# Two orders changed on one core: the last quarters of the first two batches of the output product, and the group's diagonal read ahead of the last decay product

## The chip, the cores and the metric

The program runs on one core of a Trainium2 chip. The metric is device microseconds of one execution: lower is better. The time before is the median of three runs, 1655.9 us (1655.17 to 1656.36).

## What is computed

One decoder layer, post-norm, over 8 sequences of 128 tokens with 512 channels. The change lies in its first part, a state-space mixer (Mamba-2 like) with 128 heads of 64 channels in 8 groups:

```
proj = einsum('bsd,ed->bse', x, in_proj_w)          # gate | hs,B,C | dt
hBC  = silu(causal_conv4(hs,B,C) + conv_b)
L    = exp(segsum(dt * A))                          # decay, lower triangle
Y    = einsum('bzlhn,bzshn,bhzls,bzshp->bzlhp', C, B, L, hs * dt)  + hs * D
g    = Y * silu(gate)
gg   = g.reshape(b, s, 8, 1024)                     # groups of 16 heads
gg   = gg * rsqrt(mean(gg * gg, -1) + 1e-5)
x    = layernorm(x + (gg * norm_w) @ out_proj_w.T)
...                                                  # cross-attention, gated FFN, two more layernorms
```

Two things of this matter here. The output product (the last line but one) adds up over all 8192 channels, and the root mean square of a group is a factor per token, so that the kernel may multiply a group's output product by it afterwards. The mean of squares of a group is a sum over its 1024 channels.

## The kernel before

**Tiles and steps.** The 8192 channels are 64 tiles of 128 (two heads each), 8 tiles to a group (TPG = 8), and the program runs 72 steps: in each group one step for its B and C, then one for each tile t. A step's projections for the next tile run on TensorE (PE) in three single-pass products for each k: two `heads` and two `gates` calls of 12 matmuls each (`project`, lines 252 to 258). All 1024 tokens are handled as two halves of 512 (four batches each), and banks of PSUM come in pairs: `ps_hs`, `ps_gate`, `ps_dec`, `ps_y`.

**One tile.** ScalarE (ACT) and VectorE (DVE) make the causal convolution and its silu; GpSimd (POOL) makes the differences of the decay's running sums (lines 380 to 394: `affine_select` at L384, an add at L394) for the next tile, in two halves; ACT takes their exponential, and DVE multiplies it by the products of C and B: `decay(t, q)`, line 797 to 801, four quarters q, each 128x512, which it counts in `m_ok`. PE multiplies these by the scaled inputs in `outputs(t, 0)` and `outputs(t, 1)` (lines 1186 to 1200), 32 small matmuls in all: the first half needs quarters 0 and 1, the second quarters 2 and 3 (`m_ok` at 4t+2 and 4t+4). Behind them stand the transposes of the next tile (L1183). DVE then forms g, ACT rounds it into `g_hi`, and DVE writes the rest into `g_lo` (`g_low`, lines 814 to 820, counted in `g_lo_ok`).

**The output product.** Every four tiles (TPH = 4), `group_products(t)` (lines 1234 to 1249) multiplies their g by the weights of the output: for each batch b four quarters n (the four tiles), each of three matmuls (`out_products`, L1205 to L1207), 96 matmuls in all. A batch uses the bank `ps_hs[b % 2]`. The last quarter (n = 3) waits for `g_lo_ok`, since it is of the tile just made. DVE moves each finished batch into `g_acc` (`keep_products`, lines 862 to 879: L877 copies, L879 adds) when `o_ps` tells that it is done, and counts that in `gacc_ok`; the batch after the next waits for it, since it writes the same bank. In the first half of a group DVE also adds the group before, scaled, into `acc` between two copies (L777). `group_products` is called 15 times: 8 times in the middle of a group (the first one without the addition at L777, as there is no group before), and 7 times at its end.

**The mean of squares.** At a group's end POOL splits the sum of squares into two parts (lines 411 to 418), and in the first tile's step of the next group (t % 8 = 0, 7 times) PE multiplies them by ones: `square_sums` (lines 1209 to 1217), four matmuls into both banks `ps_y`, so that each row of a 128x128 block holds the same sums. DVE's `group_variance` (lines 850 to 860) takes the diagonal of each of the eight blocks into a column of `rstd_g` (L855, counted in `ss_diag`, four blocks from each bank), and one instruction over these eight columns (L859) divides and adds epsilon, counted in `rstd_v`. `outputs(t, 0)` of that step overwrites the bank, so PE waits for `rstd_v` ahead of it (L1317).

**Order.** Each engine runs its instructions in the order in which its block of the program has them; the order of a step is written by hand there: PE's at lines 1276 to 1323, DVE's at 881 to 938, ACT's at 594 to 653, POOL's at 430 to 454. DMAs are issued by SyncE.

Of the kernel before, what the change touches and what calls it, by code (L numbers as in the profile page):

```python
# [30 lines left out]
BATCH = 8  # L31
# [5 lines left out]
HB = HALF // SEQ  # L37
# [4 lines left out]
TPG = TILES // GROUPS  # L42
TPH = 4
# [33 lines left out]
def build(nc, x_nat, x_t, w_in, conv_w, conv_b, dt_bias, a_log, d_skip, norm_w, w_out, ctx_nat, ctx_t, attn_mask,  # L77
# [4 lines left out]
    with ctx:  # L82
# [10 lines left out]
        ps_hs = [bank("ps_hs0"), bank("ps_hs1")]  # L93
# [132 lines left out]
        def need(eng, semaphore, value):  # L226

            if value > 0:
                eng.wait_ge(semaphore, value)
# [515 lines left out]
        def _(dve):  # L745
# [51 lines left out]
            def decay(t, q):  # L797

                dve.wait_ge(S["exp_ok"], 4 * t + q + 1)
                v.tensor_tensor(flat(m_sb[:, q]), ps_dec[q % 2][:, :], flat(half(cb, q // 2)), ALU.mult)\  # L800
                    .then_inc(S["m_ok"], 1)
# [48 lines left out]
            def group_variance(g):  # L850

                dve.wait_ge(S["ss_ps"], g)
                for b in range(BATCH):
                    cols = slice(b % HB * SEQ, (b % HB + 1) * SEQ)
                    v.tensor_tensor_reduce(out=sq_tmp[:, b // HB, cols], in0=ps_y[b // HB][:, cols], in1=ident[:, :],  # L855
                                           scale=1.0, scalar=0.0, op0=ALU.mult, op1=ALU.add,
                                           accum_out=rstd_g[:, b:b + 1]).then_inc(S["ss_diag"], 1)
                dve.wait_ge(S["ss_diag"], BATCH * g)
                v.tensor_scalar(rstd_g[:, :], rstd_g[:, :], 1.0 / (TPG * P), EPS, ALU.mult, ALU.add)\  # L859
                    .then_inc(S["rstd_v"], 1)  # L860
# [20 lines left out]
            for s in range(STEPS):  # L881
                more = s + 1 < STEPS
                if holds_bc(s):
                    g = s // PER
                    t = tile_at(s - 1)
                    if s:
                        combine(t, 0)
                        combine(t, 1)
                    taps(s + 1, 0, 0)
                    if s:  # L890
                        g_low(t, 0)
                    taps(s + 1, 0, 1)
                    if s:
                        g_low(t, 1)
                        keep_products(t)
                    keep_cb(g, 0)
                    keep_cb(g, 1)
                    continue
                t = tile_at(s)
                inner = t % TPG > 0  # L900
                if not more:
                    combine(t - 1, 0)
                    decay(t, 0)
                    combine(t - 1, 1)
                elif inner:
                    combine(t - 1, 0)
                    combine(t - 1, 1)
                else:
                    dve.wait_ge(S["cb_sb"], 2 * (t // TPG) + 2)
                if more and t:  # L910
                    decay(t, 0)
                scale_dt(t, 0)
                if not more:
                    decay(t, 1)
                    g_low(t - 1, 0)
                    scale_dt(t, 1)
                    decay(t, 2)
                    g_low(t - 1, 1)
                    decay(t, 3)
                    continue  # L920
                scale_dt(t, 1)
                if t == 0:
                    decay(t, 0)
                decay(t, 1)
                taps(s + 1, 0, 0)
                decay(t, 2)
                taps(s + 1, 0, 1)
                decay(t, 3)
                if t and not inner:
                    group_variance(t // TPG)  # L930
                if inner:
                    g_low(t - 1, 0)
                    g_low(t - 1, 1)
                if holds_bc(s + 1):
                    taps(s + 1, 1, 0)
                    taps(s + 1, 1, 1)
                if inner and t % TPH == 0:
                    keep_products(t - 1)
# [129 lines left out]
            for i in range(CHUNKS + 3):  # L1068
# [7 lines left out]
                if i % 2 == 0 and i >= 8:  # L1076
                    n = (i - 8) // 2
# [61 lines left out]
        def _(pe):  # L1139
# [46 lines left out]
            def outputs(t, bh):  # L1186

                pe.wait_ge(S["m_ok"], 4 * t + 2 * bh + 2)
                if t == TILES - 1:
                    pe.wait_ge(S["xdt_ok"], 2 * t + bh + 1)  # L1190
                    pe.wait_ge(S["g_lo_ok"], 2 * t - 1 + bh)
                elif bh == 0:
                    pe.wait_ge(S["xdt_ok"], 2 * t + 2)
                    need(pe, S["g_lo_ok"], 2 * t)
                for b in range(HB):
                    for e in range(2):
                        mm = pe.matmul(ps_y[bh][e * HD:(e + 1) * HD, b * SEQ:(b + 1) * SEQ],  # L1197
                                       xdt[:, bh * HB + b, e * HD:(e + 1) * HD], m_sb[:, 2 * bh + e, b, :],
                                       start=True, stop=True)
                mm.then_inc(S["y_ps"], 1)  # L1200

            def out_products(b, j, ps):

                cols = slice(b * SEQ, (b + 1) * SEQ)
                pe.matmul(ps, g_hi[:, j, cols], wo_hi[:, j, :], start=(j == 0), stop=False)  # L1205
                pe.matmul(ps, g_hi[:, j, cols], wo_lo[:, j, :], start=False, stop=False)  # L1206
                return pe.matmul(ps, g_lo[:, j, cols], wo_hi[:, j, :], start=False, stop=(j == TPH - 1))  # L1207
# [26 lines left out]
            def group_products(t):  # L1234

                done = BATCH * (t // TPH)
                pe.wait_ge(S["wo_lo_ok"], t + 1)
                for b in range(2):
                    for n in range(TPH - 1):
                        out_products(b, n, ps_hs[b][:, :])  # L1240
                for b in range(BATCH):
                    ps = ps_hs[b % 2][:, :]
                    if b % HB == 0:
                        pe.wait_ge(S["g_lo_ok"], 2 * t + 1 + b // HB)
                    if b >= 2:
                        pe.wait_ge(S["gacc_ok"], done + b - 1)
                        for n in range(TPH - 1):
                            out_products(b, n, ps)
                    out_products(b, TPH - 1, ps).then_inc(S["o_ps"], 1)

            def last_products(batches, ns):
# [24 lines left out]
            for s in range(STEPS):  # L1276
                more = s + 1 < STEPS
                t = tile_at(s)
                if more:
                    pe.wait_ge(S["w_lo_ok"], s + 2)  # L1280
                    free_hs(s)
                    kept = t if holds_bc(s) or t % TPG == 0 else t - 1
                    need(pe, S["gacc_ok"], BATCH * (kept // TPH))
                    heads(s + 1, 0)
                    if s == 0:
                        pe.wait_ge(S["tap"], 6)
                    heads(s + 1, 1)
                    if s == 0:
                        pe.wait_ge(S["ident_ok"], 1)
                        pe.wait_ge(S["dt_act"], 5)  # L1290
                        pe.wait_ge(S["dt_dve"], 5)
                        turn_all(dt_v, "dt_tr")
                        cb_products(s)
                    if t and t % TPG == 0 and not holds_bc(s):
                        square_sums(t // TPG - 1)
                    free_gate(s, 0)
                    gates(s + 1, 0)
                    if s == 0:
                        pe.wait_ge(S["dt_tok_ok"], 2)
                        pe.wait_ge(S["dt_dve"], 15)  # L1300
                        turn_all(dt_w, "cum_tr")
                    free_gate(s, 1)
                    gates(s + 1, 1)
                if holds_bc(s):
                    if s:
                        free_hs(s + 1)
                        group_products(tile_at(s - 1))
                        cb_products(s)
                    transposes(s + 1)
                    continue  # L1310
                if t % TPG == TPH:
                    free_hs(s + 1)
                    group_products(t - 1)
                if t == 0:
                    pe.wait_ge(S["neg_cum_ok"], 2)
                elif t % TPG == 0:
                    pe.wait_ge(S["rstd_v"], t // TPG)  # L1317
                if not more:
                    break
                outputs(t, 0)  # L1320
                outputs(t, 1)
                if not holds_bc(s + 1):
                    transposes(s + 1)
# [199 lines left out]
```

## Time and profile before

| what | value |
| --- | --- |
| median of three runs | 1655.9 us (1655.17 to 1656.36) |
| the profiled execution's own time | 1657.49 us |
| its span, first to last instruction | 1655.7 us |
| PE matmuls busy | 1620.0 us, 98% |
| DVE / ACT / POOL busy | 72% / 57% / 58% |
| mean granted TensorE clock | 0.994 |

The span is what the profile's rows cover; the profiled execution's own time has 1.8 us around it and is 1.6 us above the median of the runs. A PE row's duration is longer than the distance to the next one, as matmuls are pipelined: distances of starts tell where PE lost time, not the busy share. A row's "idle before" names what released the wait. PEld is PE's loading of weights, which runs beside the matmuls.

### The profile page before, as it was taken

What the parts mean: (1) busy time and instruction counts of PE and PEld (TensorE: products, weight loads), DVE (VectorE), ACT (ScalarE), POOL (GpSimd) and SP (SyncE); (2) the same over time, 40 slices, a digit from 0 to 9 for tenths busy, and PEclk for the clock granted to TensorE, in tenths of its full rate; (3) what the DMA queues carried; (4) which work ended last, traced back from release to release, by engine and by line L of the source; (5) the groups of instructions that cost most, each with busy time, mean ns of one, the idle gap of its engine ahead of it and who ended that gap; (6) DMA issues with size and microseconds to landing.
All of it is one profiled execution on the core that took longest, in us unless ns stands there. A gap on an engine that the chain in (4) does not pass through costs nothing.

```text
span 1655.7 us, 25594 instructions
## 1 busy us (share of the span) xinstructions
PE 1620.0 (98%) x9120; PEld 1273.1 (77%) x9120; DVE 1194.6 (72%) x2366; ACT 950.9 (57%) x1584; POOL 963.0 (58%) x727
## 2 busy tenths in 40 slices
PE   9999999999999999999999999999999998889998
PEld 7788888888888888888888888888888885444646
DVE  7767687767876786768686868586858679996433
ACT  6765376546744583558364837383738365995231
POOL 2977487657856694659474948494938563331000
PEclk9999999999999999999999999999999999999999
DMA  5432133213422241224131423141314172000000
GB/s 195 150 102 86 49 112 125 77 58 102 134 65 70 89 134 58 89 87 132 51 102 59 134 75 103 48 143 58 123 45 134 57 106 107 1 20 20 13 14 26
DMA packets 76547, 138.85 MB, mean 84 GB/s; under 512 B 6786, under 2 KB 13954, under 8 KB 76164
## 3 DMA queue, kind: packets, MB, share of 16 engines
q1 hardware_dynamic: 76420, 137.21, 26.2%
q8 instruction: 73, 1.20, 0.3%
q14 instruction: 54, 0.44, 0.1%
HBM read 134.55 MB, written 2.63 MB: 83 GB/s over the span
## 4 chain that ended last, share of the span: by engine, by line
PE 87%; DVE 9%; issue 1%; ACT 1%; DMA 1%; POOL 0%; SPq 0%; DVEq 0%; ACTq 0%; POOLq 0%
PE ps_hs L248 7%; PE ps_hs L250 7%; PE ps_hs L249 7%; PE ps_y L1197 7%; PE ps_gate L249 7%; PE ps_gate L248 7%; PE ps_gate L250 7%; PE ps_hs L1205 7%; PE ps_hs L1207 6%; PE ps_hs L1206 6%; PE ps_gate L1183 4%; PE ps_y L1483 3%; PE ps_hs L1445 3%; PE ps_dec L1445 3%; DVE conv L765 2%; DVE pr L1030 2%
## 5 line engine op out<-in xcount | busy, mean ns | idle before, releaser
L765 DVE SCALAR_TENSOR_TENSOR conv<-ps_hs,cw,conv 128x508 f32<-128x508 f32 (+2 forms) x432 | 320.3, 742 | 31.4 <-ACT conv L530 20.2
L394 POOL TENSOR_TENSOR cum_bc<-cum_bc,neg_cum 128x1024 f32<-128x1024 f32 x128 | 247.5, 1934 | 10.8 <-DMA cum_bc<-cum_scratch 0.2
L248 PE MATMUL ps_hs<-x_hi,w_hi 128*128 128x512 f32 x576 | 231.6, 402 | 0.0
L250 PE MATMUL ps_hs<-x_hi,w_lo 128*128 128x512 f32 x576 | 225.3, 391 | 0.0
L249 PE MATMUL ps_hs<-x_lo,w_hi 128*128 128x512 f32 x576 | 224.5, 390 | 0.0
L248 PE MATMUL ps_gate<-x_hi,w_hi 128*128 128x512 f32 x576 | 224.5, 390 | 0.0
L249 PE MATMUL ps_gate<-x_lo,w_hi 128*128 128x512 f32 x576 | 224.4, 390 | 0.0
L250 PE MATMUL ps_gate<-x_hi,w_lo 128*128 128x512 f32 x576 | 224.4, 390 | 0.0
L1205 PE MATMUL ps_hs<-wo_hi,g_hi 128*128 128x512 f32 x488 | 192.6, 395 | 1.9 <-DVE g_acc L877 1.1
L1206 PE MATMUL ps_hs<-wo_lo,g_hi 128*128 128x512 f32 x488 | 190.7, 391 | 0.0
L1207 PE MATMUL ps_hs<-wo_hi,g_lo 128*128 128x512 f32 x488 | 190.6, 391 | 0.0
L800 DVE TENSOR_TENSOR m_sb<-ps_dec,cb 128x512 f32<-128x512 f32 x256 | 174.3, 681 | 12.4 <-ACT ps_dec L563 12.2
L568 ACT ACTIVATE g_hi<-ps_y 128x512 fp32r<-128x512 f32 x128 | 75.3, 588 | 182.5 <-DVE ps_y L812 182.3
L367 POOL TENSOR_TENSOR w_lo<-w_raw,w_hi 128x1024 fp32r<-128x1024 f32 (+1 forms) x72 | 172.2, 2392 | 8.2 <-ACT w_hi L494 2.5
L563 ACT ACT_TABLE_LOAD x64 | 82.1, 1283 | 163.1 <-DVE cb L772 162.0
L563 ACT ACTIVATE ps_dec<-cum_bc 128x512 f32<-128x512 f32 x256 | 149.4, 600 | 36.0 <-DVE m_sb L800 29.8
L384 POOL TENSOR_SCALAR_AFFINE_SELECT cum_bc<-cum_bc 128x1024 f32<-128x1024 f32 x128 | 139.8, 1092 | 36.9 <-DMA cum_bc<-cum_scratch 35.9
L530 ACT ACTIVATE conv<-ps_hs,cbias,cw 128x512 f32<-128x512 f32 x144 | 112.6, 782 | 65.4 <-PE ps_hs L250 65.2
L406 POOL TENSOR_TENSOR sq_acc<-sq_acc,sq_tmp 128x512 f32<-128x512 f32 x110 | 140.6, 1296 | 10.1 <-ACT sq_tmp L571 10.1
L808 DVE SCALAR_TENSOR_TENSOR ps_y<-hs,d_col,ps_y 128x512 f32<-128x512 f32 x128 | 96.0, 750 | 67.5 <-PE ps_y L1197 67.5
L1197 PEld LDWEIGHTS ps_y<-m_sb,xdt 128*64 128x64 f32 x2048 | 110.5, 137 | 27.5 <-issue 20.6
L451 POOL CAST wo_hi<-wo_sc 128x512 fp32r<-128x512 f32 x64 | 39.1, 610 | 158.7 <-PE ps_hs L1207 158.7
(172 smaller groups left out, 3330.8 us busy)
## 6 DMA issues: line engine op xcount, KB each, us to landing
cum_bc<-cum_scratch SPq DMA_DIRECT2D x128, 512.0 KB, 4.1
w_raw<-w_in SPq DMA_DIRECT2D x145, 256.0 KB, 4.6
wo_raw<-w_out SPq DMA_DIRECT2D x64, 256.0 KB, 4.9
g_acc<-x_t SPq DMA_DIRECT2D x4, 512.0 KB, 5.6
acc<-x_nat SPq DMA_DIRECT2D x1, 2048.0 KB, 10.0
k_rep<-ctx_t SPq DMA_DIRECT2D x8, 256.0 KB, 12.6
out<-y_out SPq DMA_DIRECT2D x8, 256.0 KB, 2.0
wg_sb<-w_gate SPq DMA_DIRECT2D x1, 1792.0 KB, 16.9
```

The costliest lines, as they stand in the source:

```text
L248: eng.matmul(ps, whi, xhi, start=(k == 0), stop=False)
L249: eng.matmul(ps, whi, xlo, start=False, stop=False)
L250: return eng.matmul(ps, wlo, xhi, start=False, stop=(k == n - 1))
L367: return gp.tensor_tensor(w_lo[slot][:, subs], w_raw[slot][:, subs], w_hi[slot][:, subs].bitcast(F32), ALU.subtract)
L394: gp.tensor_tensor(part, part, start.broadcast_to([P, 2, HB, SEQ]), ALU.add).then_inc(S["bc_ok"], 1)
L563: sc.activation(ps_dec[e][:, :], cum_bc[bh][:, e, :], ACT.Exp).then_inc(S["exp_ok"], 1)
L765: v.scalar_tensor_tensor(out=dst, in0=src, scalar=cw[:, at, TAPS - 1 - n:TAPS - n], in1=dst, op0=ALU.mult, op1=ALU.add).then_inc(S["tap"], 1)
L800: v.tensor_tensor(flat(m_sb[:, q]), ps_dec[q % 2][:, :], flat(half(cb, q // 2)), ALU.mult)\
L1197: mm = pe.matmul(ps_y[bh][e * HD:(e + 1) * HD, b * SEQ:(b + 1) * SEQ], xdt[:, bh * HB + b, e * HD:(e + 1) * HD], m_sb[:, 2 * bh + e, b, :] ...
L1205: pe.matmul(ps, g_hi[:, j, cols], wo_hi[:, j, :], start=(j == 0), stop=False)
L1206: pe.matmul(ps, g_hi[:, j, cols], wo_lo[:, j, :], start=False, stop=False)
L1207: return pe.matmul(ps, g_lo[:, j, cols], wo_hi[:, j, :], start=False, stop=(j == TPH - 1))
```

## The change

In `group_products` the last quarter of batch 0 now stands before the last two quarters of batch 1. The wait for `g_lo_ok` of the first half stands before that. In PE's queue the first 24 matmuls are, before: batch 0 quarters 0 to 2, batch 1 quarters 0 to 2, wait, batch 0 quarter 3, batch 1 quarter 3; after: batch 0 quarters 0 to 2, batch 1 quarters 0 and 1, wait, batch 0 quarter 3, batch 1 quarters 2 and 3. From batch 2 on nothing differs.

In the steps with t % 8 = 0 (t > 0), DVE runs `group_variance` ahead of `decay(t, 3)`, and PE's one wait for `rstd_v` is replaced by a wait in each half of `outputs`: for the four diagonals of the bank that this half overwrites. The count is the same: 8 diagonals for each group.

```diff
@@ DVE, a tile's step
                 taps(s + 1, 0, 1)
-                decay(t, 3)
                 if t and not inner:
                     group_variance(t // TPG)
+                decay(t, 3)
                 if inner:
@@ PE, outputs(t, bh)
                     need(pe, S["g_lo_ok"], 2 * t)
+                if t and t % TPG == 0:
+                    pe.wait_ge(S["ss_diag"], BATCH * (t // TPG - 1) + HB * (bh + 1))
                 for b in range(HB):
@@ PE, group_products(t)
                 pe.wait_ge(S["wo_lo_ok"], t + 1)
-                for b in range(2):
+                for n in range(TPH - 1):
+                    out_products(0, n, ps_hs[0][:, :])
+                for n in range(TPH - 2):
+                    out_products(1, n, ps_hs[1][:, :])
+                pe.wait_ge(S["g_lo_ok"], 2 * t + 1)
+                out_products(0, TPH - 1, ps_hs[0][:, :]).then_inc(S["o_ps"], 1)
+                out_products(1, TPH - 2, ps_hs[1][:, :])
+                out_products(1, TPH - 1, ps_hs[1][:, :]).then_inc(S["o_ps"], 1)
+                for b in range(2, BATCH):
+                    ps = ps_hs[b % 2][:, :]
+                    if b == HB:
+                        pe.wait_ge(S["g_lo_ok"], 2 * t + 2)
+                    pe.wait_ge(S["gacc_ok"], done + b - 1)
                     for n in range(TPH - 1):
-                        out_products(b, n, ps_hs[b][:, :])
-                for b in range(BATCH):
-                    ps = ps_hs[b % 2][:, :]
-                    if b % HB == 0:
-                        pe.wait_ge(S["g_lo_ok"], 2 * t + 1 + b // HB)
-                    if b >= 2:
-                        pe.wait_ge(S["gacc_ok"], done + b - 1)
-                        for n in range(TPH - 1):
-                            out_products(b, n, ps)
+                        out_products(b, n, ps)
                     out_products(b, TPH - 1, ps).then_inc(S["o_ps"], 1)
@@ PE, a tile's step
                 if t == 0:
                     pe.wait_ge(S["neg_cum_ok"], 2)
-                elif t % TPG == 0:
-                    pe.wait_ge(S["rstd_v"], t // TPG)
```

## Rows read from the trace of the kernel before

**Rows 1.** The profile's page: busy time by engine, and the chain that ended last.

```profile
PE 1620.0 (98%) x9120; PEld 1273.1 (77%) x9120; DVE 1194.6 (72%) x2366; ACT 950.9 (57%) x1584; POOL 963.0 (58%) x727
...
PE 87%; DVE 9%; issue 1%; ACT 1%; DMA 1%; POOL 0%; SPq 0%; DVEq 0%; ACTq 0%; POOLq 0%
```

**Rows 2.** Waits, first 1346 us: waiting engine and line, releaser: us, times, longest.

```profile
PEld ps_y L1197 <- issue: 19.9, 56, 0.5
...
PEld ps_y L1197 <- DVE rstd_g L859: 4.8, 7, 1.3
PEld ps_hs L1205 <- DVE g_acc L877: 4.6, 8, 0.6
PEld ps_hs L1205 <- DVE g_acc L879: 3.7, 7, 0.5
```

**Rows 3.** Timeline of PE in the first output product: start, duration, instruction.

```profile
114.30 0.39 PE L1205 MATMUL ps_hs<-wo_hi,g_hi 128*128 128x512 f32 x1
...
114.75 0.39 PE L1207 MATMUL ps_hs<-wo_hi,g_lo 128*128 128x512 f32 x1
...
115.43 0.39 PE L1207 MATMUL ps_hs<-wo_hi,g_lo 128*128 128x512 f32 x1
115.92 0.50 PE L1205 MATMUL ps_hs<-wo_hi,g_hi 128*128 128x512 f32 x1
116.26 0.40 PE L1206 MATMUL ps_hs<-wo_lo,g_hi 128*128 128x512 f32 x1
```

**Rows 4.** Timeline of DVE around that product.

```profile
108.75 1.28 DVE L819 TENSOR_TENSOR g_lo<-ps_y,g_hi 128x512 fp32r<-128x512 f32 x2
115.18 1.49 DVE L877 COPY g_acc<-ps_hs 128x512 f32<-128x512 f32 x2 [5.15 <-PE ps_hs L1207]
```

**Rows 5.** Timeline of DVE around the third output product, with the group's addition.

```profile
279.12 1.09 DVE L777 SCALAR_TENSOR_TENSOR acc<-g_acc,rstd_g,acc 128x512 f32<-128x512 f32 x1
284.19 0.69 DVE L877 COPY g_acc<-ps_hs 128x512 f32<-128x512 f32 x1 [3.97 <-PE ps_hs L1207]
```

**Rows 6.** Timeline of PE in that third output product.

```profile
284.39 0.39 PE L1207 MATMUL ps_hs<-wo_hi,g_lo 128*128 128x512 f32 x1
284.94 0.50 PE L1205 MATMUL ps_hs<-wo_hi,g_hi 128*128 128x512 f32 x1 [0.16 <-DVE g_acc L877]
```

**Rows 7.** Timeline of PE, third step of a group's first tile.

```profile
562.61 1.97 PE L1197 MATMUL ps_y<-m_sb,xdt 128*64 128x128 f32 x32 [0.85 <-DVE rstd_g L859]
564.51 0.66 PE L1183 MATMUL ps_gate<-ident,hs 128*128 128x128 f32 x4
```

**Rows 8.** Timeline of DVE in that step.

```profile
558.55 0.68 DVE L800 TENSOR_TENSOR m_sb<-ps_dec,cb 128x512 f32<-128x512 f32 x1
...
560.95 1.61 DVE L859 TENSOR_SCALAR rstd_g<-rstd_g 128x8 f32<-128x8 f32 x1
```

**Rows 9.** Timeline of POOL in that step.

```profile
559.44 1.09 POOL L384 TENSOR_SCALAR_AFFINE_SELECT cum_bc<-cum_bc 128x1024 f32<-128x1024 f32 x1 [0.82 <-DMA cum_bc<-cum_scratch]
560.62 1.91 POOL L394 TENSOR_TENSOR cum_bc<-cum_bc,neg_cum 128x1024 f32<-128x1024 f32 x1
...
563.16 1.27 POOL L453 TENSOR_TENSOR wo_lo<-wo_sc,wo_hi 128x512 fp32r<-128x512 f32 x1
```

**Rows 10.** L859 alone in windows: stretch, length, DVE busy; the sum is of seven.

```profile
560.00:563.00 3.00, 1.61 (x1) 1.00 0.02 7
730.00:733.00 3.00, 1.23 (x1) 1.00 0.00 1
...
1069.00:1072.00 3.00, 1.07 (x1) 1.00 0.00 0
...
sum 21.00, DVE 7.12; mean DVE 1.02
```

**Rows 11.** Timeline of POOL while L777 of rows 5 ran.

```profile
278.59 1.09 POOL L384 TENSOR_SCALAR_AFFINE_SELECT cum_bc<-cum_bc 128x1024 f32<-128x1024 f32 x1
279.76 2.23 POOL L394 TENSOR_TENSOR cum_bc<-cum_bc,neg_cum 128x1024 f32<-128x1024 f32 x1
```

## The prediction, before any result

> **What bounds the kernel now.** I read the page first. PE's matmuls are busy 98% of the span and make 87% of the chain that ended last [rows 1], so time can only be won where PE's next matmul starts late. The waits of PE come next, since a busy row of a pipelined engine hides short gaps. In the first 1346 us, all of the mixer but its end, three groups are what this change touches: weight loads of the small output matmuls (L1197) released by the variance (L859), 7 times, and those of the output product (L1205) released by DVE's move out of the bank, 8 times by the copy and 7 by the add [rows 2]. Then the timeline shows where a start is late.
>
> In the output product the matmuls start every 0.23 us (114.75 to 115.43 is three of them) until batch 2 begins: 115.92 comes 0.49 after 115.43, and the next matmul, 116.26, comes 0.34 later [rows 3]. The reader is to see that this is the only break in 96 matmuls, and that its releaser is DVE's move of batch 0. In the variance's step the 32 small matmuls began only at 562.61, just behind the end of L859 at 560.95 + 1.61 = 562.56 [rows 7, 8]. L859 works on eight columns, yet takes 1.61. It ends 0.03 behind the end of POOL's L394, 560.62 + 1.91 = 562.53 [rows 9]; so it does in all seven places. It is held by POOL.
>
> **The output product, cost.** Nothing is added: 24 matmuls stand in another order, with the same loads and the same number of waits. Batch 0 used to end with the matmul that starts at 114.75; DVE's move started 0.43 later, at 115.18 [rows 3, 4]. In the new order three matmuls of batch 1 that stood ahead of it stand behind it, so batch 0 ends 3 x 0.227 = 0.68 earlier and batch 1 where it did. The delay that batch 2 sees now is 0.49 - 0.23 = 0.26 plus 0.34 - 0.23 = 0.11 for the restart, 0.37 in all. There are 8 products with a break of 0.49 and 7 with 0.55, all of these 7 in the middle of a group, where DVE also adds the group before: 284.39 to 284.94 [rows 6]; their sum is 0.32 + 0.11 = 0.43. That makes 8 x 0.37 + 7 x 0.43 = **6.0 us**. The other end is the weight loads' idle time, 4.6 + 3.7 = 8.3 us [rows 2], which counts the little that any load idles too; I take 6.0, as the starts of matmuls are what adds up to the span.
>
> Does all of the break go? The tighter kind decides. The move starts at 284.19 now, would start at 283.51, lasts 0.69 [rows 5], and with the 0.06 to PE (284.88 to 284.94) the bank is free at 284.26. Batch 2's weights could be wanted at the start of the matmul before, 284.39 at the earliest [rows 6]: 0.13 to spare. So yes, barely, and half of it remaining is a rival below.
>
> The wait that moves is the one for `g_lo`, three matmuls earlier. Before, it stood ahead of 114.30 and cost nothing; it will stand at 113.62. `g_lo` was complete at 108.75 + 1.28 = 110.03 [rows 3, 4]: 3.6 us early. At the groups' ends DVE's order gives a like margin. Queued behind it on PE is the whole product; with that margin nothing waits, so I cost it at nothing. DVE is idle for 5.15 us before the first move [rows 4], so an earlier `o_ps` is taken at once; POOL and the weight DMAs count `o_ps` and `gacc_ok` at the product's end, and follow PE.
>
> **The variance's step, cost.** Seven weight loads idled 4.8 us where 56 others idled 19.9, 0.36 each [rows 2]: 4.8 - 7 x 0.36 = **2.3 us** are lost here. L859 takes 7.12 us in the seven places [rows 10], so a place loses what L859 takes over (7.12 - 2.3) / 7 = 0.69: the third 0.92, the fourth 0.54, the sixth 0.38, four others 0.5 together.
>
> PE no longer waits for L859 but for diagonals. `group_variance` takes the place of `decay(t, 3)`, so it comes at most 0.68 earlier [rows 8]; its last diagonal is over before L859 starts, at 560.95 - 0.68 = 560.27 here, 2.3 us before the matmuls start. The diagonal waits cost nothing. What is late next is `decay(t, 3)`: it now stands behind L859 on DVE, and the second 16 matmuls need it. If L859 still ends with L394, at T, this product ends at T + 0.68 and PE sees it 0.05 later: T + 0.73. Now the second half starts at T + 0.05 and half of 564.51 - 562.61 = 1.90 behind [rows 7], T + 1.00. So with POOL in the way a place gains at most 0.27, whatever it lost: the third gives up 0.65, the fourth 0.27, the sixth 0.11, in all 1.03, and 2.3 - 1.0 = 1.3 us are left. By L859's place alone, without POOL, all 2.3 would go.
>
> In the third place L859 would be ready at 560.27 to 560.35, while POOL still runs L384 to 560.53, before L394 starts at 560.62 [rows 9]. The nearest row for that is L777: it began at 279.12 inside an L384 that ended at 279.68, took 1.09, and the L394 behind that L384 took 2.23 instead of 1.91 [rows 5, 9, 11]: DVE's waiting instruction got in between. So I give the third place its whole 0.92: 1.3 + 0.65 = **1.9 us**. The ends are 2.3 (held nowhere) and 0.8 (held everywhere, and each of four late second halves pays a restart of 0.11 as in rows 3). The Trainium skill, SBUF — State Buffer, section Who interferes with whom, speaks against this move: it says that VectorE and GpSimd share one pair of ports under an exclusive lock, that a `tensor_scalar` in a two-port mode takes it, and that whichever starts first keeps it for its whole instruction. The seven ends at L394's end agree with it; by it the late `decay` follows a blocked instruction, and part two is 1.3 to 1.9 instead of 2.3.
>
> Nothing else waits for `decay(t, 3)` soon: ACT's next use of that bank is a step later. L859's own reader, ACT's root, comes in the next step too, and the earlier diagonals do not wait for PE's sums: these stand ahead of 24 gate matmuls, 24 x 0.23 = 5.5 us, so they are over by 561.69 - 5.5 = 556.2 (561.69 is where the small matmuls could start), and DVE gets to them at 558.55 [rows 8].
>
> **Sum.** 6.0 + 1.9 = 7.9 us off the profiled execution's own 1657.49, 1649.6. That execution is 1.6 above the median of the runs, so against 1655.9 it is **1648.0**.
>
> **Rivals.**
> - *The move comes too late for half the break.* The spare 0.13 is small. If the end of batch 0 reaches DVE 0.3 later than now, as its matmuls stand between another bank's, about half of 6.0 stays: 3.0 + 1.9 = 4.9, 1651.0. For: the margin. Against: in the first kind the spare is larger, and PE signals other batches at the same distance.
> - *Given back.* PE arrives 0.4 earlier and some producer that does not follow PE (a DMA, POOL's splitting of weights) is late at the next wait: no change, 1655.9. Against: in the 1346 us PE's waits on these are absent from the largest groups, and POOL is 58% busy [rows 1].
> - *Slower: L859 loses its turn.* In its new place L859 waits longer. If POOL's next instructions, L451 and L453, pass it as well, it ends with L453 at 563.16 + 1.27 = 564.43 [rows 9] instead of 562.56, `decay(t, 3)` ends 0.68 later, and the second half starts at 565.2 instead of 563.56: 1.6 us in each of seven places, 11.4 less the first part's 6.0, 5.4 slower: 1661.3. It decides when L859 is passed over at L394's end. Against: at that end it has won seven times out of seven.
> - *The change does not do what it says*, as `g_lo` is late at its earlier place: it would have to slip by over 3.6 us; no row comes near, and I give it no chance of its own.
>
> **Numbers.** The forecast has 0.75; half the break 0.09; given back 0.11; slower 0.05. A difference of about 0.2%, 3.3 us, is what a measurement of this kernel can tell from none. Forecast and half break are faster: 0.84; given back is the same: 0.11; slower 0.05. The forecast's own range is 1647.0 (2.3 for part two, the runs' lower spread of 0.7) to 1649.6 (0.8, and the spread of 0.5). The range must reach the half break with that spread, 1651.6, and below the upper ends, 8.3 + 2.3: 1645.3. It leaves out given back and slower, 0.16.
>
> **What would show it.** In the changed profile the 24th to 25th matmul of each product would stand 0.23 apart, and the waits on `g_acc` be gone: if 0.3 or more stays, the first step is wrong, and a wait on `g_lo` there would be a new one. The small matmuls of the seven steps would start without a wait for L859; L859 would still end with L394 in six places; in the fourth and sixth a wait for L800 of 0.1 to 0.3 would stand in the middle of the 32. A wait for a diagonal (L855) would prove my order of DVE wrong. If the breaks go and the time stays, something downstream took it back.

## The result, and the profile after

Six runs of the changed kernel gave a median of 1650.0 us (1647.3 to 1651.8), six of the kernel before 1656.0 (1655.2 to 1658.0). The ratio is 0.9954, 95% interval 0.9944 to 0.9964: 7.6 us less, 6.0 to 9.3. The profiled execution took 1650.30 against 1657.49, and its span is 1648.6 against 1655.7: 7.1 less. The forecast was 7.9 less, 1648.0. One execution of `again_2` below ran at a mean granted TensorE clock of 0.65 and took 2316.64 us; it stands in no figure here.

PE's share of the chain that ended last rose from 87% to 90%, as the page of the changed kernel shows:

```profile
PE 1612.6 (98%) x9120; PEld 1271.4 (77%) x9120; DVE 1197.8 (73%) x2366; ACT 950.9 (58%) x1584; POOL 962.6 (58%) x727
...
PE 90%; DVE 6%; issue 1%; ACT 1%; DMA 1%; POOL 0%; SPq 0%; DVEq 0%; POOLq 0%; ACTq 0%
```

The waits of the changed kernel in its first 1346 us: three of the four lines of [rows 2] are gone, and the small matmuls (L1199 here) wait on `issue` alone, 63 times where it was 56, but for three waits on `decay`'s L800, one of them 2.4 us, at the first tile, where there was one before too.

```profile
PEld ps_y L1199 <- issue: 22.9, 63, 0.5
...
PEld ps_y L1199 <- DVE m_sb L800: 2.9, 3, 2.4
```

**The output product.** Timeline of PE in the first one (answers to [rows 3]): the last matmul of batch 0, the last of batch 1, and the first two of batch 2.

```profile
115.22 0.39 PE L1209 MATMUL ps_hs<-wo_hi,g_lo 128*128 128x512 f32 x1
...
116.58 0.39 PE L1209 MATMUL ps_hs<-wo_hi,g_lo 128*128 128x512 f32 x1
116.81 0.39 PE L1207 MATMUL ps_hs<-wo_hi,g_hi 128*128 128x512 f32 x1
117.04 0.39 PE L1208 MATMUL ps_hs<-wo_lo,g_hi 128*128 128x512 f32 x1
```

Timeline of DVE there (answers to [rows 4]): `g_lo`, the moves of batches 0 and 1.

```profile
109.90 1.28 DVE L819 TENSOR_TENSOR g_lo<-ps_y,g_hi 128x512 fp32r<-128x512 f32 x2
115.65 0.69 DVE L877 COPY g_acc<-ps_hs 128x512 f32<-128x512 f32 x1 [4.47 <-PE ps_hs L1209]
117.01 0.69 DVE L877 COPY g_acc<-ps_hs 128x512 f32<-128x512 f32 x1 [0.67 <-PE ps_hs L1209]
```

The move still starts 0.43 behind its matmul (115.22 to 115.65) and ends at 116.34, 0.24 ahead of the start of batch 1's last. Batch 2 starts 0.23 behind that one. In the tighter kind, with the group's addition, the third product's move ends at 284.52, 0.19 ahead of the start of batch 1's last at 284.70. No distance above 0.23 is left in any of the 15 products: 96 matmuls take 21.53 us from the first start to the last, where they took 21.93 to 21.99.

**The variance's step.** Timelines of PE, of its weight loads and of DVE and POOL, all of the third place (answer to [rows 7 to 9]):

```profile
559.98 0.39 PE L250 MATMUL ps_gate<-x_hi,w_lo 128*128 128x512 f32 x1
560.30 2.15 PE L1199 MATMUL ps_y<-m_sb,xdt 128*64 128x128 f32 x32
562.38 0.98 PE L1183 MATMUL ps_gate<-ident,hs 128*128 128x128 f32 x7
```
```profile
560.30 0.85 PEld L1199 LDWEIGHTS ps_y<-m_sb,xdt 128*64 128x64 f32 x16 [0.35 <-issue]
561.35 0.85 PEld L1199 LDWEIGHTS ps_y<-m_sb,xdt 128*64 128x64 f32 x16 [0.20 <-DVE m_sb L800]
```
```profile
558.96 1.75 DVE L859 TENSOR_SCALAR rstd_g<-rstd_g 128x8 f32<-128x8 f32 x1
560.62 0.68 DVE L800 TENSOR_TENSOR m_sb<-ps_dec,cb 128x512 f32<-128x512 f32 x1
```
```profile
557.59 1.09 POOL L384 TENSOR_SCALAR_AFFINE_SELECT cum_bc<-cum_bc 128x1024 f32<-128x1024 f32 x1 [0.67 <-DMA cum_bc<-cum_scratch]
558.76 1.91 POOL L394 TENSOR_TENSOR cum_bc<-cum_bc,neg_cum 128x1024 f32<-128x1024 f32 x1
```

The small matmuls start 0.32 behind the last gate matmul, so they no longer wait. L859 is longer than before, 1.75 us, and still ends with L394: 560.71 and 560.67. `decay(t, 3)` follows it, ends at 561.30, and the second 16 weight loads start at 561.35, 0.20 late. Only here is a second half that late; the first place shows 0.03.

**Where the time went.** The first matmul of the first and of the fifteenth output product, in the timeline of PE of the kernel before and of the changed one:

```profile
110.22 0.39 PE L1205 MATMUL ps_hs<-wo_hi,g_hi 128*128 128x512 f32 x1
...
1294.55 0.39 PE L1205 MATMUL ps_hs<-wo_hi,g_hi 128*128 128x512 f32 x1
```
```profile
111.37 0.39 PE L1207 MATMUL ps_hs<-wo_hi,g_hi 128*128 128x512 f32 x1
...
1288.28 0.39 PE L1207 MATMUL ps_hs<-wo_hi,g_hi 128*128 128x512 f32 x1
```

Between them lie 1184.33 and 1176.91 us: 7.42 less. The same distance is the yardstick of all experiments below, since the ends of an execution vary: the first product started between 109.9 and 113.0 in the profiles here, as PE waits at the start for the split of x (in this pair 1.15 us later), and from the fifteenth product's start to the end lie 359.1 to 361.1 us. The granted clock was 1.00 throughout this stretch in every one of them. The sum of distances between starts of PE in that stretch, kind by kind: 5.94 less within the 14 output products, 2.29 less at the seven starts that waited for L859, 0.21 more in late second halves, and 0.55 more at the starts of the small matmuls one step behind the variance's; 0.05 is spread over the others. The 0.55 is not in the forecast.

### The profile page after: what moved, and what is told of

The parts are those of the page before. It is cut to its first block, busy times and chain, and to the rows that moved or that the text cites. A ratio compares the mean times of both kernels' runs of the same rounds, so it can differ in the third digit from the quotient of the medians.

```text
span 1648.6 us, 25601 instructions
## 1 busy us (share of the span) xinstructions
PE 1612.6 (98%) x9120; PEld 1271.4 (77%) x9120; DVE 1197.8 (73%) x2366; ACT 950.9 (58%) x1584; POOL 962.6 (58%) x727
## 4 chain that ended last, share of the span: by engine, by line
PE 90%; DVE 6%; issue 1%; ACT 1%; DMA 1%; POOL 0%; SPq 0%; DVEq 0%; POOLq 0%; ACTq 0%
PE ps_hs L248 8%; PE ps_hs L250 8%; PE ps_hs L249 8%; PE ps_gate L249 8%; PE ps_gate L248 8%; PE ps_gate L250 8%; PE ps_y L1199 7%; PE ps_hs L1207 7%; PE ps_hs L1208 7%; PE ps_hs L1209 7%; PE ps_gate L1183 4%; PE ps_y L1487 3%; PE ps_hs L1449 3%; PE ps_dec L1449 3%; DVE pr L1030 2%
## 5 line engine op out<-in xcount | busy, mean ns | idle before, releaser
L394 POOL TENSOR_TENSOR cum_bc<-cum_bc,neg_cum 128x1024 f32<-128x1024 f32 x128 | 247.5, 1934 | 10.8 <-DMA cum_bc<-cum_scratch 0.2
L800 DVE TENSOR_TENSOR m_sb<-ps_dec,cb 128x512 f32<-128x512 f32 x256 | 174.1, 680 | 13.8 <-ACT ps_dec L563 13.7
L384 POOL TENSOR_SCALAR_AFFINE_SELECT cum_bc<-cum_bc 128x1024 f32<-128x1024 f32 x128 | 140.0, 1094 | 37.8 <-DMA cum_bc<-cum_scratch 37.1
L1199 PEld LDWEIGHTS ps_y<-m_sb,xdt 128*64 128x64 f32 x2048 | 110.6, 137 | 26.2 <-issue 23.2
L1199 PE MATMUL ps_y<-m_sb,xdt 128*64 128x128 f32 x2048 | 126.6, 276 | 2.5 <-DVE m_sb L800 2.2
```

What stands on the lines that cost most here:

```text
L394: gp.tensor_tensor(part, part, start.broadcast_to([P, 2, HB, SEQ]), ALU.add).then_inc(S["bc_ok"], 1)
```

## The experiments

The timed ones stand beside the kernel before in the same comparison. The rows without a ratio are one profiled execution each.

| kernel | ratio to before, 95% | first to fifteenth product, us | against before |
| --- | --- | --- | --- |
| before | | 1184.34 | |
| changed, again | 0.9963 (0.9950 to 0.9975) | 1176.91 | -7.4 |
| changed, again_2 | 0.9950 (0.9937 to 0.9964) | | |
| products_only | 0.9970 (0.9959 to 0.9982) | 1177.27 | -7.1 |
| diagonal_only | 0.9996 (0.9987 to 1.0005) | 1182.81 | -1.5 |
| waits_unmoved | 0.9964 (0.9952 to 0.9977) | 1176.87 | -7.5 |
| behind_4 | | 1179.64 | -4.7 |
| behind_5 | | 1177.16 | -7.2 |
| behind_12 | | 1177.11 | -7.2 |
| add_behind | | 1176.89 | -7.5 |
| root_late | 0.9964 (0.9951 to 0.9978) | 1175.97 | -8.4 |
| root_late_no_scale | 0.9953 (0.9941 to 0.9966) | 1175.95 | -8.4 |

**The parts alone.** First the changed kernel itself, twice.

> The changed kernel itself, as the yardstick of the others on the same chip. Theory (the bank's break of 0.37 to 0.43 us in 15 places and the wait for L859 in 7 places are gone, little is lost elsewhere): 7 to 8.3 us below the kernel before, ratio 0.995 to 0.9958. Rival (the median's difference of 6.0 is the true one, the rest was chance): ratio 0.9964 or more.

> The changed kernel once more, as the yardstick on this chip: small matmuls of the tile behind the group's first tile start 0.46 us behind the last gate matmul instead of 0.32 in five or six of seven groups, 0.6 to 0.8 us together. Both theories: ratio to the kernel before 0.9955 to 0.9965.

Measured 0.9963 and 0.9950, with the first ratio of 0.9954 between them: the intervals take in both theories' times, and the trace decides: 7.43 us less again, with 5.94 in the products. The late starts that `again_2` was to show are read in `again`: 0.38 to 0.47 us in all seven groups.

The order of the product alone, group by group as in the change's third part, DVE and the waits as before:

```diff
@@ against the changed kernel: DVE, a tile's step; PE, outputs and the step
-                if t and not inner:
-                    group_variance(t // TPG)
                 decay(t, 3)
+                if t and not inner:
+                    group_variance(t // TPG)
...
-                if t and t % TPG == 0:
-                    pe.wait_ge(S["ss_diag"], BATCH * (t // TPG - 1) + HB * (bh + 1))
...
+                elif t % TPG == 0:
+                    pe.wait_ge(S["rstd_v"], t // TPG)
```

> The new order of the output product alone; the diagonal as before. Theory: 6.0 us below the kernel before (ratio 0.9964); no break of over 0.25 us between starts in the 15 products; the seven waits of PE for L859 still there, some 2.3 us together. Rival (most of the gain comes from the diagonal): under 3 us, ratio over 0.998.

Measured 0.9970: 5.0 us less, 3.0 to 6.8. All 15 products take 21.53 us, 5.94 less in the stretch. The stretch shows 7.1 less, more than this part explains, because L859 kept PE for less in this execution. The line of L859 (minimum, median, maximum in ns) and who waited for it, in `products_only`:

```profile
L859 DVE TENSOR_SCALAR rstd_g<-rstd_g x7: 276/812/1089, 224.4 to 1233.5; 128x8 f32<-128x8 f32 x7
...
  PEld ps_y L1197: 3.1, 6
```

By the distances of starts these waits were 1.02 us together instead of 2.29: what the second part can win depends on where POOL stands when L859 comes, which differs between executions. Over the seven places L859 takes 9.39 us in one execution of the changed kernel and 7.96 in `again`. Whether the new order of the product also shifts POOL against it is not shown.

The second part alone, `group_products` put back (the lines that the change had put there are left out):

```diff
@@ against the changed kernel: PE, group_products(t)
+                for b in range(2):
+                    for n in range(TPH - 1):
+                        out_products(b, n, ps_hs[b][:, :])
+                for b in range(BATCH):
...
+                    out_products(b, TPH - 1, ps).then_inc(S["o_ps"], 1)
```

> The diagonal ahead of the last decay product and the two waits alone; the output product as before. Theory: 1.3 to 2.3 us below the kernel before (ratio 0.9986 to 0.9992), the 15 breaks of 0.49 and 0.55 between starts all there. Rival (what PE gains there it loses at the next wait): no difference, and a new wait of PE for L800 or another of over 0.2 us in most of the seven places.

The timing shows no difference (0.9987 to 1.0005, which takes in the theory's end of 1.3 us); the stretch is 1.5 us shorter, with the 15 breaks all there. All seven starts are free of L859, 2.29 less, and 0.08 comes back in second halves. The rest comes back elsewhere, where I had expected nothing: the starts behind the last gate matmul, over all 49 of the stretch, gain only 1.61.

**Is the move on DVE needed?** `decay(t, 3)` ahead of the diagonal as it was, PE's waits as changed:

```diff
@@ against the changed kernel: DVE, a tile's step
-                if t and not inner:
-                    group_variance(t // TPG)
                 decay(t, 3)
+                if t and not inner:
+                    group_variance(t // TPG)
```

> The changed kernel with DVE's order as before (decay(t, 3) ahead of the diagonal); PE still waits for the diagonals half by half instead of for L859. Theory (the wait for L859 was the whole loss, and the diagonals are over 0.8 us before PE needs them even in the old order): no wait of PE for L855 or L800 in the seven steps, and a time equal to the changed kernel's or up to 0.3 us below. Rival (the move ahead of the decay is what frees PE): waits of PE for L855 of 0.2 us or more in most of the seven places and 1 to 2 us more than the changed kernel.

As the theory said: none of the seven steps has a wait of PE for L855 or in its second half, and the stretch is that of the changed kernel, 0.04 less. What frees PE is that it waits for the diagonals instead of L859. Moving them ahead of the decay adds nothing, and puts the decay behind L859.

**How far must batch 0 be moved?** Batch 1's second to last quarter was split between its three matmuls, so that four or five of its matmuls stand behind batch 0, or the whole of batch 1 (`out_part` makes those of the three that are named):

```diff
@@ behind_4 (behind_5: parts (0,) ahead, (1, 2) behind)
-                out_products(1, TPH - 2, ps_hs[1][:, :])
+                out_part(1, TPH - 2, ps_hs[1][:, :], (0, 1))
...
+                out_part(1, TPH - 2, ps_hs[1][:, :], (2,))
@@ behind_12
-                for n in range(TPH - 2):
-                    out_products(1, n, ps_hs[1][:, :])
                 pe.wait_ge(S["g_lo_ok"], 2 * t + 1)
                 out_products(0, TPH - 1, ps_hs[0][:, :]).then_inc(S["o_ps"], 1)
-                out_products(1, TPH - 2, ps_hs[1][:, :])
+                for n in range(TPH - 1):
+                    out_products(1, n, ps_hs[1][:, :])
```

> The changed kernel with four of batch 1's matmuls behind batch 0's last quarter instead of six (before: three). Theory (the bank is free 0.227 us earlier for each, and the loss is what it comes after the next start): bank free at 0.26 us behind the last start in products of the first kind and 0.32 in the second, so a start 0.26 to 0.32 us behind and the next some 0.1 late: 15 breaks that cost 0.05 to 0.2 each, 1 to 3 us. Rival (the break vanishes as soon as the matmul itself is not late): no break above 0.25 in the first kind.

> Five matmuls behind. Theory (the weights of the next batch are wanted at the start of the matmul before): the bank is free 0.04 us behind that start in the first kind and 0.1 in the second, so a small loss stays, 0.02 to 0.11 in each of 15 places, under 1.6 us in all. Rival (only the matmul's own start counts): no break at all, starts 0.23 apart throughout.

> Batch 0 whole, then batch 1 whole: twelve matmuls behind, the wait for g_lo six matmuls earlier still (after 9 of 96). Theory: g_lo is 2.2 us early there, the bank was free already, so nothing changes against the changed kernel (within 0.3 us over the 15 products). Rival (part of the break is left in the changed kernel): up to 1 us less. Rival (g_lo becomes a wait): a wait of PE for L819 in the 15 products.

PE's timeline in the first product of `behind_4`:

```profile
115.74 0.39 PE L1209 MATMUL ps_hs<-wo_hi,g_lo 128*128 128x512 f32 x1
116.01 0.50 PE L1207 MATMUL ps_hs<-wo_hi,g_hi 128*128 128x512 f32 x1
116.34 0.39 PE L1208 MATMUL ps_hs<-wo_lo,g_hi 128*128 128x512 f32 x1
```

With four the start is 0.04 late (0.09 in the second kind) and the restart costs 0.10 more, so the rival falls; a product takes 21.70 to 21.77 us, 0.17 or 0.23 too many, 3.0 us over the 15, the upper end of what was expected. With five it is 21.55, 0.02 too many in both kinds, though in the second the move ends 0.04 behind the start of the matmul before. That is the lowest end of what was expected and nearly the rival: the weights' early start costs next to nothing. With twelve it is 21.53 as with six. So six is past the point from which nothing is left, and `g_lo` is no wait even at the earliest place. (The stretch of `behind_12` is 0.2 longer than the changed kernel's, mostly as one late second half cost 0.36 in it.)

**Is L859 held by POOL?** In the seven steps the add of the second half went behind the weights' conversion on POOL:

```diff
@@ POOL, a tile's step
+                late = t > 0 and t % TPG == 0
...
-                        differences(t + 1, bh)
+                        if not (late and bh):
+                            differences(t + 1, bh)
...
+                if late:
+                    differences(t + 1, 1)
```

> The changed kernel with one thing of POOL moved: in the seven steps the second half's add (L394) stands behind the weights' conversion (L451, L453) instead of ahead of it. Theory (L859 is held while POOL runs an instruction and gets in when that ends): L859 ends within 0.05 us of the end of a POOL instruction, now L384 mostly, so it takes 0.6 us or less in most places where it took 1.2 to 1.75. Rival (L859 is slow by itself, or waits for the diagonal columns): it takes 1.2 to 1.75 us as before in most places, whatever POOL runs.

L859 (L863 in this kernel) over all seven, minimum, median and maximum in ns; then POOL's timeline around the first:

```profile
L863 DVE TENSOR_SCALAR rstd_g<-rstd_g x7: 171/172/442, 221.5 to 1230.3; 128x8 f32<-128x8 f32 x7
```
```profile
219.77 1.09 POOL L384 TENSOR_SCALAR_AFFINE_SELECT cum_bc<-cum_bc 128x1024 f32<-128x1024 f32 x1
222.22 0.61 POOL L453 CAST wo_hi<-wo_sc 128x512 fp32r<-128x512 f32 x1 [1.36 <-ACT wo_sc L595]
```

It takes 0.17 us in five of seven places. POOL stands idle there, from 220.86 to 222.22, so L859, which starts at 221.54, meets nothing; that is more than the theory's "ends with L384", and the rival falls. In the other two places (0.31 and 0.44) it does end 0.03 behind L384. What it takes beyond 0.17, up to 1.9 us in other runs, is POOL's.

**What comes back in the next step.** Behind `diagonal_only` a new question stood: where are some 0.6 us of the waits that went? The traces show it one step further. In the tile behind the group's first, the small matmuls start 0.43 or 0.46 behind the last gate matmul in six of seven groups of the changed kernel, where the other tiles have 0.32. In the kernel before they did so in two (0.46 and 0.42; a third had 0.34). PE and DVE in the second group, in the changed kernel's timelines:

```profile
405.71 0.39 PE L250 MATMUL ps_gate<-x_hi,w_lo 128*128 128x512 f32 x1
406.17 1.97 PE L1199 MATMUL ps_y<-m_sb,xdt 128*64 128x128 f32 x32
```
```profile
404.74 1.28 DVE L819 TENSOR_TENSOR g_lo<-ps_y,g_hi 128x512 fp32r<-128x512 f32 x2
```

`g_lo` of the group's first tile is complete at 406.02, just where PE would start (405.71 + 0.32 = 406.03); it starts 0.14 later than that. What else that start needs, the first two quarters of `decay` and the scaled inputs, was ready by 398.90. In the kernel before the same pair of rows reads, for PE:

```profile
406.39 0.39 PE L250 MATMUL ps_gate<-x_hi,w_lo 128*128 128x512 f32 x1
406.72 1.97 PE L1197 MATMUL ps_y<-m_sb,xdt 128*64 128x128 f32 x32
```

What sets `g_lo`'s time is the start of that step on ACT, where the group's root stands ahead of the exponentials (the changed kernel's timeline of ACT):

```profile
392.97 1.28 ACT L576 ACT_TABLE_LOAD   x1
394.26 0.21 ACT L576 ACTIVATE rstd_g<-rstd_g 128x8 f32<-128x8 f32 x1
394.49 1.28 ACT L563 ACT_TABLE_LOAD   x1
395.78 1.12 ACT L563 ACTIVATE ps_dec<-cum_bc 128x512 f32<-128x512 f32 x2
```

Two table loads and the root, 2.8 us, start as the last gate's silu ends, whatever the small matmuls do. While these waited for L859, all PE work behind them was later against this chain, and `g_lo` was in time. The kernel before shows it too: the groups late there are the first, second and seventh, whose waits for L859 were 0.00, 0.13 and 0.04 us; the four with 0.28 or more have 0.32. To tell, the root was moved to the end of the fifth tile's step, where ACT idles beside the output product:

```diff
@@ ACT, a tile's step
-                if t > 1 and t % TPG == 1:
-                    root_group(t // TPG - 1)
                 decay(t, 0)
...
                     gate(s + 1, 1)
+                if t > TPG and t % TPG == TPH:
+                    root_group(t // TPG - 1)
```

> The changed kernel with ACT's root of the group moved from the start of the group's second tile's step to the end of its fifth's, where PE runs the output product for 22 us. Theory (the root and its two table loads, 2.8 us, stand ahead of that step's exponentials, so g_lo is late for PE by 0.14 us there, which the wait for L859 used to hide): the starts at 0.46 become 0.32 in all seven groups, 0.6 to 0.8 us less between the first and the last output product than in the changed kernel, no new wait in the output product. Rival (g_lo is late by DVE's own order, or the 0.46 is the cost of one more wait): they stay at 0.46 and the time is the changed kernel's.

PE and DVE at the same place with the root late:

```profile
405.57 0.39 PE L250 MATMUL ps_gate<-x_hi,w_lo 128*128 128x512 f32 x1
405.89 1.31 PE L1199 MATMUL ps_y<-m_sb,xdt 128*64 128x128 f32 x20
```
```profile
404.33 1.28 DVE L819 TENSOR_TENSOR g_lo<-ps_y,g_hi 128x512 fp32r<-128x512 f32 x2
```

All seven are at 0.32, and the stretch is 0.94 shorter than the changed kernel's (0.2 of it second halves that were not late in this execution), the products at 21.53 as before. The theory holds. DVE now waits some 18 us in all for the root, off PE's path; in the third product it is ready again 0.9 us before the first move. The time of the whole, 0.9964, does not tell it from the changed kernel's: 0.9 us is less than the ends of an execution vary.

**A candidate for the best**, with DVE's old order and L859 left out; the diagonal's own scale and start value do what it did:

```diff
@@ on root_late and waits_unmoved
-                                           scale=1.0, scalar=0.0, op0=ALU.mult, op1=ALU.add,
+                                           scale=1.0 / (TPG * P), scalar=EPS, op0=ALU.mult, op1=ALU.add,
...
-                dve.wait_ge(S["ss_diag"], BATCH * g)
-                v.tensor_scalar(rstd_g[:, :], rstd_g[:, :], 1.0 / (TPG * P), EPS, ALU.mult, ALU.add)\
-                    .then_inc(S["rstd_v"], 1)
...
-                act.wait_ge(S["rstd_v"], g + 1)
+                if g + 1 < GROUPS:
+                    act.wait_ge(S["ss_diag"], BATCH * (g + 1))
+                else:
+                    act.wait_ge(S["rstd_v"], 1)
...
-            pe.wait_ge(S["rstd_v"], GROUPS)
+            pe.wait_ge(S["rstd_v"], 1)
```

> Candidate for the best: the root late, DVE's old order (decay ahead of the diagonal), and no L859: the diagonal's own scale and start value do its work, and ACT waits for the diagonals. Theory: no wait of PE in the seven steps nor in those behind them; 0.15 to 0.35 us less between the first and the last output product than the root late alone (what late second halves cost), 1176.9 - 0.8 - 0.2 = about 1175.9 us. Rival (the diagonals in the old place are late for PE): waits of PE for the diagonal, 1177 or more.

1175.95 us in the stretch, 8.4 less than before, with no wait of PE in the variance's steps or behind them; ratio 0.9953. The further 0.2 against `root_late` did not come, as that kernel's execution had no late second half to save. It is the shortest stretch of all, by 0.02, but by time it cannot be told from the changed kernel.

## Why the prediction was right, and where a step missed

**The output product** was the forecast's main term, 6.0 us by breaks of 0.37 and 0.43. Measured are 0.40 and 0.46 for each product (21.93 and 21.99 to 21.53), 8 x 0.40 + 7 x 0.46 = 6.4; the break's two late starts were counted, the few hundredths behind them not. That the move would be in time held, with a spare to the start of the matmul before of 0.24 in the first kind and 0.19 in the second; with the 0.06 to PE that is the forecast's 0.13. "Barely" was too strict: `behind_5` shows that a few hundredths less than none cost only 0.02. The rival "half of the break stays" has its place at four matmuls behind, not six.

**The variance's step.** The 2.3 us of waiting for L859 went whole, diagonals cost nothing, and the late `decay(t, 3)` was what could come late, as forecast. Its price stood at the wrong places: the forecast had nothing in the third, 0.27 in the fourth and 0.11 in the sixth; measured are 0.18 in the third, 0.03 in the first and nothing elsewhere. It carried L394's end over from one execution, place by place. In the third and fourth place that end lies 0.83 and 0.46 us behind the moment where PE could start (0.32 behind the last gate matmul) in the kernel before, 0.38 and 0.11 in the changed one. The 2.3 us are one execution's for the same reason; in `products_only` these waits were 1.0. That one place would get in between L384 and L394 was right in kind and not in place: it was the sixth, where in the changed kernel DVE and POOL read

```profile
1063.40 0.61 DVE L859 TENSOR_SCALAR rstd_g<-rstd_g 128x8 f32<-128x8 f32 x1
```
```profile
1062.89 1.09 POOL L384 TENSOR_SCALAR_AFFINE_SELECT cum_bc<-cum_bc 128x1024 f32<-128x1024 f32 x1 [1.01 <-DMA cum_bc<-cum_scratch]
1064.07 1.91 POOL L394 TENSOR_TENSOR cum_bc<-cum_bc,neg_cum 128x1024 f32<-128x1024 f32 x1
```

L859 ends at 1064.01, 0.03 behind L384 and before L394 begins. POOL's L384 waits for a DMA, so which place that is changes from one execution to the next. The Trainium skill, SBUF — State Buffer, section Who interferes with whom, states an exclusive lock on the ports that VectorE and GpSimd share, kept for a whole instruction. The traces agree with it: L859 ended 0.03 behind a POOL instruction in all seven places of the changed kernel, and took 0.17 us in `add_behind` where POOL was idle.

**The step that failed** is the second part's 1.9 us, which keeps every wait that goes and puts what comes one step later at nothing. "Nothing else waits for `decay(t, 3)` soon" held by itself: in `waits_unmoved`, where that product is not moved, the next step is late all the same (0.46 in all seven groups). But I looked only for who waits for the moved work and not for what the old wait had hidden: the root's table loads on ACT, which follow the gates and not the small matmuls, make `g_lo` late by 0.14 us in the next step. Of the second part 0.55 came back there, and 0.21 in second halves, so it was worth 1.5 us in the trace instead of 1.9. The rival "given back" named the right kind of thing, at about 14 times the size measured, and the wrong engines. `root_late` shows the cause.

**The sum**: forecast 7.9, in the stretch 7.4 measured, with 0.45 more for the fifteenth product, which lies behind it. That these meet is luck in part: the products gave 0.4 more than forecast (6.4 for 6.0) and the second part 0.4 less (1.5 for 1.9). In the span 7.1, as the start came 1.15 us later in this execution and the end 0.4 earlier; 7.6 by the ratio, 6.0 by the medians, which vary by some 4 us from run to run.

## What to carry to other kernels

Where two banks alternate, finish the first bank's sum early by putting work of the second behind it: count how many matmuls stand between the signal and the reuse, against the move's time (here 0.43 or 0.48 until it starts and 0.69 for itself, about five matmuls of 0.227 us). A wait should name the last thing that reads the data, not the last instruction of the helper: waiting for the diagonals instead of the scaling behind them freed the 2.3 us, with no work moved. And when a wait is removed, look for the chains on other engines that did not depend on it; they were hidden by it and are next.

## What the runs showed of the hardware that was not expected

L859, an instruction of VectorE over 8 columns, took 0.17 us beside an idle GpSimd and up to 1.92 us (in `behind_12`) beside its adds and selects: its length says nothing of its work. The reciprocal at L783 over the same 8 columns took 0.19 us inside a running select in the kernel before (278.90 to 279.09, POOL's L384 from 278.59 to 279.68), so not every VectorE instruction is held. A stalled row of 512-column matmuls costs about 0.1 us more behind the stall (0.34 or 0.33 to the next start instead of 0.23), so in `behind_4` a start 0.04 late cost 0.17 in all.
